# Two-layer graph attention: edge codes transposed by a DMA instead of by TensorE, with half of the branch flags on ScalarE

### What does this kernel compute?

```python
def _L0_gnn_ref(node_features, adjacency_matrix, W, b_W, a_vec, b_a):
    h = node_features @ W.T + b_W
    a1, a2 = (a_vec[:D_OUT], a_vec[D_OUT:])
    e = (h @ a1)[:, None] + (h @ a2)[None, :] + b_a[0]
    e = jnp.where(e > 0, e, 0.2 * e)
    scores = jnp.where(adjacency_matrix > 0, e, jnp.float32(NEG_INF))
    attention = jax.nn.softmax(scores, axis=1)
    return attention @ h
...
def _L1_gnn_ref(X, A, W_fc, b_fc, w_att, b_att):
    H = X @ W_fc + b_fc
    scores = (H @ w_att[:d])[:, None] + (H @ w_att[d:])[None, :] + b_att
    alpha = jax.nn.softmax(jnp.where(A > 0, scores, NEG_INF), axis=1)
    return alpha @ H
x = _layernorm(x + _L0_gnn_ref(x, adj, ...), axis=-1)
x = _layernorm(x + _L1_gnn_ref(x, adj, ...), axis=-1)
```

### What was edited?

The byte of an edge now carries a one-bit flag in a place that the four quarters can share: VectorE shifts and ors the four quarters into one row of codes (`make_codes`), and a DMA transpose of 16-bit elements, issued on SyncE's queue between the loads of the adjacency quarters, writes the words (`turn_words`). A 16-bit element holds two neighbouring sources, so nodes are dealt to tiles by even and odd index, and TensorE reads its stationary operand from the masks with a step of two bytes (`stationary`), in layer 1 too. `pack` and `copy_words` are gone. The branch flags of quarters 2 and 3 are made by ScalarE with Sign (`make_signs`), those of quarters 0 and 1 by VectorE in one instruction. Edge work on each engine runs one tile further ahead. Several small buffers now share storage.

```diff
+    adj_v = adj.rearrange("(k p e) (q c) -> e k p q c", p=P, e=2, q=QUARTERS)
+    x_chunks = x.rearrange("(c k p e) d -> c p k (e d)", k=XT // 2, p=P, e=2)
...
+        edges = sb("edges", [P, QUARTERS, CH], U8)
+        codes = sb("codes", [P, 2, CH], U8)
+        words = sb("words", [P, 2, QK, P], U16)
+        masks = sb("masks", [P, 2, 2, TILES // 2, 2 * P], U8)
...
+        def stationary(mask, j):
+
+            return mask[:, j // 2, :].rearrange("p (i e) -> p i e", e=2)[:, :, j % 2].bitcast(F8)
...
+            def feed(q, n, u=0):
+                sp.wait_ge(present_made, 4 * (2 * u + n - 1) + q + 1)
+                sp.dma_start(adj_in[:, q, :], adj_v[n % 2, ds(u + n // 2, 1), :, q, :].rearrange(
+                    "o p c -> p (o c)")).then_inc(adj_landed[q], 16)
...
+            def turn_words(n, u=0):
+                t, b = 2 * u + n, n % 2
+                sp.wait_ge(codes_made, t + 1)
+                if n >= 2:
+                    sp.wait_ge(masks_made, t - 1)
+                    sp.wait_ge(words_stored[b], 16 * (u + n // 2))
+                sp.sem_inc(sp_passed, 1)
+                sp.dma_start_transpose(words[:, b], codes[:, b, :].bitcast(U16)).then_inc(words_turned[b], 16)
...
+            def store_words(n, u=0):
+                t, b = 2 * u + n, n % 2
+                sp.wait_ge(words_turned[b], 16 * (u + n // 2 + 1))
+                sp.dma_start(row(words_dram, t), words[:, b].rearrange("p k i -> p (k i)")).then_inc(
                     words_stored[b], 16)
...
+            def iteration(n, u=0, fed=True, turned=True, stored=True):
+                if stored:
+                    store_words(n + 1, u)
+                if n >= 2:
+                    residual(n, u)
+                if fed:
+                    feed(0, n + 4, u)
+                    feed(1, n + 4, u)
+                if turned:
+                    turn_words(n + 2, u)
+                if fed:
+                    feed(2, n + 4, u)
+                    feed(3, n + 4, u)
+                if n >= 2:
+                    store_xh(n - 2, u)
...
+                nc.scalar.copy(s2_row[:, ds(c * XC, XC)].rearrange("p (k i e) -> p k e i", k=XT // 2, e=2),
+                               s2_ps[b].rearrange("p (k e i) -> p k e i", k=XT // 2, e=2)).then_inc(s2_copied, 1)
...
+            def make_present(q, n, u=0):
+                t = 2 * u + n
                 act.wait_ge(adj_landed[q], 16 * t + 16)
-                if nth:
-                    act.wait_ge(edges_made, 4 * t - 4 + q + 1)
+                if n:
+                    act.wait_ge(edges_low if q < 2 else edges_high, t)
                 act.sem_inc(act_passed, 1)
 
-                nc.scalar.activation(present[:, q, :].bitcast(F8), adj_in[:, q, :], ACT.Sigmoid,
+                nc.scalar.activation(present[:, q, :].bitcast(FLAG), adj_in[:, q, :], ACT.Sigmoid,
                                      bias=sig_bias[:, 0:1], scale=64.0, saturate=False).then_inc(present_made, 1)
 
+            def make_signs(q, n, u=0):
+                t = 2 * u + n
+                if n:
+                    act.wait_ge(codes_made, t)
+                act.sem_inc(act_passed, 1)
+                nc.scalar.activation(edges[:, q, :].bitcast(I8), s2_row[:, q * CH:(q + 1) * CH], ACT.Sign,
+                                     bias=neg_thr[:, ds(t, 1)]).then_inc(signs_made, 1)
...
-            def copy_words(t, b, half, free=None):
-                act.wait_ge(packed, 2 * t + half + 1)
-                if free is not None:
-                    act.wait_ge(masks_made, t - 1)
-                    act.wait_ge(words_stored[b], 16 * free)
-                nc.scalar.copy(words[:, b, half],
-                               pack_ps[half][:, 0:JQ * WORDS].rearrange("p (j w) -> p j w", w=WORDS)).then_inc(
-                    words_made, 1)
...
+            P_, S_ = make_present, make_signs
+            flags_beside = (
+                ((P_, 0, 1), (P_, 1, 1)), ((S_, 2, 1), (P_, 2, 1)), ((S_, 3, 1), (P_, 3, 1)),
+                ((P_, 0, 2), (P_, 1, 2)), ((S_, 2, 2), (P_, 2, 2)), ((S_, 3, 2), (P_, 3, 2)),
+                ((P_, 0, 3), (P_, 1, 3)), ((S_, 2, 3), (P_, 2, 3)))
             for n in range(NG):
...
+            def iteration(n, u=0, last=False):
+                copy_acc(n - 1, u)
+                if n >= 3:
+                    copy_x1T(n - 2, u)
                 if not last:
-                    make_present(t + 2, 0, 1)
-                copy_words(t + 1, 1 - b, 0, free)
-                if not last:
-                    make_present(t + 2, 1, 1)
-                copy_words(t + 1, 1 - b, 1, free)
-                copy_x1T(t - 1)
-                if not last:
-                    make_present(t + 2, 2, 1)
-                    make_present(t + 2, 3, 1)
-
-
-            iteration(2, 0, 1, older=False)
+                    make_present(0, n + 3, u)
+                    make_present(1, n + 3, u)
+                    make_signs(2, n + 3, u)
+                    make_present(2, n + 3, u)
+                    make_signs(3, n + 3, u)
+                    make_present(3, n + 3, u)
+                if n == 2:
+                    copy_x1T(0)
...
+            def make_branch(n, u=0):
+                t = 2 * u + n
+                if n:
+                    dve.wait_ge(codes_made, t)
+                nc.vector.tensor_scalar(edges[:, 0:2, :].rearrange("p q c -> p (q c)"), s2_row[:, 0:2 * CH],
                                         thr[:, ds(t, 1)], NEG_BYTE, ALU.is_gt, ALU.add).then_inc(
                     branch_made, 1)
 
-            def make_edges(t, q):
-                dve.wait_ge(branch_made, 4 * t + q + 1)
-                dve.wait_ge(present_made, 4 * t + q + 1)
-                nc.vector.scalar_tensor_tensor(branch[:, q, :].bitcast(U32), present[:, q, :].bitcast(U32), 1,
-                                               branch[:, q, :].bitcast(U32), ALU.logical_shift_right,
-                                               ALU.bitwise_and).then_inc(edges_made, 1)
-                if q % 2:
-
-                    dve.wait_ge(edges_made, 4 * t + q + 1)
-                    nc.vector.scalar_tensor_tensor(branch[:, q - 1, :].bitcast(U32), branch[:, q - 1, :].bitcast(U32), 2,
-                                                   branch[:, q, :].bitcast(U32), ALU.logical_shift_right,
-                                                   ALU.bitwise_or).then_inc(pairs_made, 1)
+            def make_edges_low(n, u=0):
+                t = 2 * u + n
+                dve.wait_ge(branch_made, t + 1)
+                dve.wait_ge(present_made, 4 * t + 2)
+                to = edges[:, 0:2, :].rearrange("p q c -> p (q c)").bitcast(U32)
+                nc.vector.tensor_tensor(to, present[:, 0:2, :].rearrange("p q c -> p (q c)").bitcast(U32), to,
+                                        ALU.bitwise_and).then_inc(edges_low, 1)
+
+            def make_edges_high(n, u=0):
+                t = 2 * u + n
+                dve.wait_ge(signs_made, 2 * t + 2)
+                dve.wait_ge(present_made, 4 * t + 4)
+                to = edges[:, 2:4, :].rearrange("p q c -> p (q c)").bitcast(U32)
+                nc.vector.scalar_tensor_tensor(to, to, POS_BITS,
+                                               present[:, 2:4, :].rearrange("p q c -> p (q c)").bitcast(U32),
+                                               ALU.bitwise_xor, ALU.bitwise_and).then_inc(edges_high, 1)
+
+            def make_codes(n, u=0):
+                t, b = 2 * u + n, n % 2
+                dve.wait_ge(edges_low, t + 1)
+                dve.wait_ge(edges_high, t + 1)
+                of = edges[:, :, :].rearrange("p (h o) c -> p o h c", o=2).bitcast(U32)
+                nc.vector.scalar_tensor_tensor(of[:, 0], of[:, 1], 2, of[:, 0], ALU.logical_shift_left,
+                                               ALU.bitwise_or).then_inc(pairs_made, 1)
+                dve.wait_ge(pairs_made, t + 1)
+                if n >= 2:
+                    dve.wait_ge(words_turned[b], 16 * (u + n // 2))
+                nc.vector.scalar_tensor_tensor(codes[:, b, :].bitcast(U32), of[:, 0, 0], 4, of[:, 0, 1],
+                                               ALU.logical_shift_right, ALU.bitwise_or).then_inc(codes_made, 1)
...
             def unpack(src, dst, odd):
 
-                to = dst.bitcast(U16).rearrange("p (h e j) i -> p h e j i", h=PAIRS, e=2)
-                for k in range(DIGITS):
-                    for e in range(2):
-                        left = 6 - 4 * k - 2 * e - odd
-                        last = nc.vector.tensor_scalar(
-                            to[:, :, e, :, WORDS * k:WORDS * (k + 1)], src, abs(left), MASK,
-                            ALU.logical_shift_left if left >= 0 else ALU.logical_shift_right, ALU.bitwise_and)
+                for q in range(QUARTERS):
+                    left = 6 - 2 * q - odd
+                    last = nc.vector.tensor_scalar(
+                        dst[:, QK * q:QK * (q + 1)].rearrange("p k i -> p (k i)").bitcast(U16),
```

(170 more changed lines are left out.)

170 lines of the change are left out of this document (69 added, 101 removed).

### What did one profiled run look like?

The page is one execution under the profiler, slowest core; times in us unless marked ns, Lnnn a source line. Parts: engine busy times, 40 slices in busy tenths (PEclk is TensorE's granted clock), DMA queues, the critical chain, the costliest instruction groups (busy, mean ns, idle before and its releaser), DMA issues.

```text
span 1611.2 us, 41218 instructions
## 1 busy us (share of the span) xinstructions
PE 1509.2 (94%) x14760; PEld 1298.7 (81%) x14760; DVE 1353.1 (84%) x3073; ACT 716.3 (44%) x734; POOL 187.7 (12%) x360
## 2 busy tenths in 40 slices
PE   7267999999999999999999999997699999999998
PEld 5146888888888888888888888886488888888887
DVE  4898999999999999999999999996776666666665
ACT  4556666666566666656666666661300000000000
POOL 0352000000000000000000000001411101101011
PEclk9679999999999999999999999999799999999999
DMA  5435878777787877778787777864121121111120
GB/s 178 173 136 180 318 275 322 282 303 297 285 320 276 323 280 299 302 281 321 277 320 283 295 306 279 322 260 125 46 60 57 52 57 53 56 57 52 55 59 23
DMA packets 110532, 332.12 MB, mean 206 GB/s; under 512 B 11312, under 2 KB 61360, under 8 KB 77744
## 3 DMA queue, kind: packets, MB, share of 16 engines
q1 hardware_dynamic: 108352, 327.20, 54.5%
q10 hardware_dynamic: 2160, 4.66, 0.9%
HBM read 302.46 MB, written 29.36 MB: 206 GB/s over the span
## 4 chain that ended last, share of the span: by engine, by line
DVE 40%; PE 31%; issue 14%; ACT 8%; POOL 4%; DVEq 1%; DMA 0%; ACTq 0%; POOLq 0%
PE psum L1097 28%; DVE branch L588 11%; DVE masks L697 9%; DVE branch L595 8%; ACT present L423 7%; POOL rstd L899 3%; DVE total L728 2%; DVE guarded L733 1%; DVE pre L738 1%; DVE bn L740 1%; DVE num L730 1%; PE psum L1002 1%; DVE rden L736 1%; PE psum L964 1%; POOL veps L897 1%
## 5 line engine op out<-in xcount | busy, mean ns | idle before, releaser
L1002 PE MATMUL psum<-wts_neg,masks 128*128 128x258 f16 x3968 | 889.2, 273 | 2.0 <-DVE masks L697 2.0
L1002 PE MATMUL psum<-wts_pos,masks 128*128 128x258 f16 x3968 | 889.3, 273 | 0.0
L423 ACT ACTIVATE present<-adj_in,sig_bias 128x2048 fp8e4<-128x2048 int32 x256 | 505.7, 1999 | 35.3 <-DVE branch L595 32.8
L1097 PE MATMUL psum<-wts_pos,masks 128*128 128x258 f16 x3968 | 443.7, 273 | 0.0
L1097 PEld LDWEIGHTS psum<-wts_pos,masks 128*128 128x128 fp8e4 x3968 | 386.0, 97 | 57.5
L1002 PEld LDWEIGHTS psum<-wts_neg,masks 128*128 128x128 fp8e4 x3968 | 388.8, 98 | 52.3 <-issue 2.7
L1002 PEld LDWEIGHTS psum<-wts_pos,masks 128*128 128x128 fp8e4 x3968 | 386.9, 98 | 48.9
L588 DVE TENSOR_SCALAR branch<-s_row,thr 128x2048 uint8<-128x2048 f32 x256 | 322.2, 1279 | 0.0
L697 DVE TENSOR_SCALAR masks<-words 128x1024 uint16<-128x1024 uint16 x768 | 274.0, 425 | 52.6 <-PE psum L1097 47.0
L553 ACT COPY acc<-psum 128x258 f32<-128x258 f32 x64 | 24.0, 375 | 422.0 <-PE psum L1097 420.3
L897 POOL TENSOR_TENSOR veps<-mv,eps 128x1 f32<-128x1 f32 x128 | 24.3, 190 | 1301.1 <-DVE mv L742 1301.1
(11 more groups left out here) (124 smaller groups left out, 862.1 us busy)
## 6 DMA issues: line engine op xcount, KB each, us to landing
adj_in<-in_adj SPq DMA_DIRECT2D x252, 1024.0 KB, 6.9
words_dram<-words SPq DMA_DIRECT2D x64, 256.0 KB, 7.9
present<-words_dram SPq DMA_DIRECT2D x64, 256.0 KB, 2.6
xh_dram<-xh SPq DMA_DIRECT2D x64, 128.0 KB, 1.7
masks<-in_x SPq DMA_DIRECT2D x16, 256.0 KB, 3.7
adj_in<-in_adj ACTq DMA_DIRECT2D x4, 1024.0 KB, 4.8
x_res<-in_x SPq DMA_DIRECT2D x64, 64.0 KB, 7.3
adj_in<-xh_dram SPq DMA_DIRECT2D x8, 512.0 KB, 7.2
```

Of the source, the lines that this page charges most:

```text
L423: nc.scalar.activation(present[:, q, :].bitcast(F8), adj_in[:, q, :], ACT.Sigmoid, bias=sig_bias[:, 0:1], scale=64.0, saturate=False).then ...
L1002: last = nc.tensor.matmul(acc_ps[b][kind][:, 0:COLS], masks[:, b, kind, j, :].bitcast(F8), wts[:, j, :], start=(n == 0), stop=(n == TILES ...
L1097: last = nc.tensor.matmul(acc_ps[b][0][:, 0:COLS], mask1(t, b)[:, j, :].bitcast(F8), wts_pos[:, j, :], start=(j == 0), stop=(j == TILES - 1))
```

### How fast was the old version?

| | us |
|---|---|
| time, median of 3 (lowest to highest) | 1613.68 (1612.38 to 1615.83) |
| span of the profiled execution | 1611.2 |
| TensorE matmul busy | 1509.2 (94%) |
| TensorE weight load busy | 1298.7 (81%) |
| VectorE busy | 1353.1 (84%) |
| ScalarE busy | 716.3 (44%) |
| GpSimd busy | 187.7 (12%) |

### What happened to the run time?

Change in run time: -3.3%.

The changed kernel takes 1560.18 us (1559.13 to 1561.15), the kernel before 1613.03 us beside it: a ratio of 0.967 (95% interval 0.966 to 0.968), 53 us faster. The forecast was 1551 us.

A forecast was written before the change was run, and what follows sets the result against it. The prediction took TensorE to bound layer 0's tiles: 62 tiles save 1.1 us each, 68 us, the ramp costs 5 us and layer 1 stays, so 1613.7 - 68 + 5 = about 1551 us, range 1528 to 1625 us.

The forecast's parts named there:

- TensorE is the bound in layer 0.: Layer 0's tiles: TensorE, busy 158.67 of 160 us, sets the tile of 15.6 us; VectorE is busy 151.55, ScalarE 100.92.
- The packing costs 1.1 us per tile.: Layer 0's tiles: TensorE loses packing of 11.1 us in the window, 1.1 us per tile, which leaves 14.5 us.
- VectorE and ScalarE stay under 14.5 us.: Layer 0's tiles: VectorE goes from 14.8 to 12.9 us, ScalarE from 9.8 to about 13 us, both under 14.5.
- A stationary operand read with a step of two bytes loads as fast.: TensorE's operand loads: a two-byte step is as fast as packed, the condition for 14.5 us a tile.
- The transpose adds 0.7 us of DMA time.: DMA in layer 0's tiles: moving 256 KB adds 0.7 us to 12.0 us, giving 12.7 us, under 14.5.
- The rival of the prediction: DMA in layer 0: transpose takes 5 us a tile, DMA needs 17 us, kernel about 1700 us; slower at 0.19.
- The ramp costs 5 us.: Ramp: ScalarE gets more flags to make, charged at 5 us.
- the 68 forecast: Layer 0: some 62 tiles save 1.1 us each, 68 us.

### Why the forecast of the time held though its reason did not

**What made the kernel faster.** Two limits lay 0.4 us apart in a tile of layer 0, and the change lowered both. The loop of VectorE's instructions (masks, flags, edges, fold) set the tile at 15.64 us. TensorE stood behind it with 15.23 us, of which the packing was 0.78, and was held in each tile at the transposition of VectorE's normalised rows. The change took two of four branch flags off VectorE, and took the packing off TensorE; TensorE then sets the tile with 14.42 us. Each half was measured by itself. With the packing cut from 32 matmuls a tile to 2 in the kernel before, nothing changed (1613.2 us against 1612.7). With two of four flags cut to a sixteenth of their columns in the kernel before, it took 1588.1 us. In the changed kernel, with a plain copy in place of the transpose (1560.2 us), putting the packing matmuls back gave 1608.0 us, and putting the flags back on VectorE gave 1639.3 us, slower than the kernel before. So of 1.2 us a tile, 0.4 came from VectorE's relief, 0.8 from the packing's removal, and the second part was to be had only behind the first. That the forecast of 1551 us came near 1560 us is in part luck: the removal of TensorE's packing, which it took for the whole gain, is worth nothing without the relief of VectorE, which it counted as a side matter, and two errors of size ran against each other (below).

**"TensorE is the bound in layer 0."** This step, from which the prediction took its gain, failed. It rested on the busy share: 158.67 of 160 us for TensorE against 151.55 for VectorE. But the chain of work that ended last was VectorE 40% and TensorE 31%, and the latter was mostly layer 1; within the tiles of layer 0 that were looked at it held no TensorE step at all. TensorE's busy time looked full although it had slack: a product counts as busy for 0.27 us while a new one starts every 0.11 us, so that of a hold of 0.28 us in each tile only 0.12 us showed as idle. With VectorE out of the way TensorE did a tile in 15.23 us, not in the 15.5 that its busy time gave. VectorE, busy 95%, had almost no waits to give back (2.6 us recorded in 160): it was the engine with nothing to spare.

**"The packing costs 1.1 us per tile."** Mis-sized: the busy time of the group said 1.1; where TensorE sets the tile (the kernel before with flags cut, the changed kernel with the packing put back) the two packs of a tile take 0.78 us in the chain. The error was made good by another: the sum took 1.1 us from VectorE's 15.6 us, where it should have taken 0.78 us from TensorE's 15.23. Both ways lead to about 14.5 us, and 14.42 us was measured.

**"VectorE and ScalarE stay under 14.5 us."** Right: in a tile of 14.42 us VectorE is busy 12.7 to 12.9 and ScalarE 12.3 to 12.7 (140.82 and 137.01 of 160 us in one window, 143.63 and 141.03 in the next).

**"A stationary operand read with a step of two bytes loads as fast."** Right. The weight loads take 97 ns as before, and the part of layer 1 with 62 tiles took 443.4 us in both kernels.

**"The transpose adds 0.7 us of DMA time."** Mis-sized, without effect. From 640 to 800 us the DMA share went from 0.76 of 15.64 us (11.9 us) to 1.04 of 14.42 us (15.0 us): 3.1 us of packet time a tile. A plain copy at its place gives 0.95, 13.7 us, so by difference moving the bytes adds 1.8 us and transposing them 1.3 us more, in smaller packets (3408 under 512 B in 32 us, against 281). The time of the kernel was 1560.18 us with the transpose and 1560.21 us with the copy, so the 15.0 us, more than the tile's 14.42, held nothing up; packet times on one DMA engine overlap. The Trainium skill, page "Advanced Engine Details and Errata", section "X-Bar Transpose (TRN2)", says that transposing DMAs are as fast as regular ones. In time to land the trace agrees: from 640 to 672 us 7.9 us for the transpose, 8.1 us for the plain copy, and over 47 of each from 320 to 1000 us 7.3 and 7.9 us, both queued among adjacency loads; in DMA share it does not, by the 1.3 us. The rival of the prediction, a DMA that becomes the limit at 17 us a tile, did not come about.

**"The ramp costs 5 us."** Too little, and this is where the forecast of 1551 us and the measured 1560 part. The 62 tiles at 1.22 us are 76 us, 8 more than the 68 forecast. Against them stand some 25 us of losses where 5 had been charged. The ramp, ahead of these tiles, took 8.0 us more: ScalarE makes 16 flag passes among the halves of the weights where it made 8, and TensorE's waits for weight halves there went from 13.1 to 24.6 us (read from the traces; no run changed this). Then TensorE stood 12.0 us in its first full tile behind one small copy, which ScalarE had in line after six passes of 2 us and a wait of 1.6 us for VectorE's codes. The way into layer 1 took 4.4 us more, with TensorE waiting 9.6 us for the last normalised rows (5.6 us before). The first two tiles of layer 1 took 0.9 us more. 76 - 8 - 12 - 4 - 1 is 51, against 52 measured between the profiled executions; the kernel before had small waits in its first tiles too (its 62 tiles took 973.3 us, 15.70 each). Moving the one copy ahead gained 4.9 us, and a wait of 6.1 us for VectorE's rows took the place of the rest. What the best order of the ramp would give was not tried further.

### What carries over to other kernels?

When two engines are busy for over 90% of a stretch, read the chain of waits in one period of it before the busy shares: the engine whose steps close the loop sets the period, and the other one's relief is worth nothing until it has moved. Where the chain says "issue", look in the engine's timeline whether it was idle at all. Price a removed piece of work as the step that it takes in a chain, not as its group's busy time, and expect only the distance to the next limit from relieving the first. A deeper prefetch is paid for in the ramp: look at what stands in line ahead of the small steps there.

### What did the hardware show beside this?

GpSimd's addition of one column (128x1) took 190 ns on average in the kernel before. In the changed kernel, where VectorE's flag instruction of 4096 float elements now starts at about the same time, it takes 2.28 us. The two engines in one tile of the changed kernel (start us, us, engine, line):

```profile
651.10 2.35 DVE L622 TENSOR_SCALAR edges<-s_row,thr 128x4096 uint8<-128x4096 f32 x1
```

```profile
651.22 2.27 POOL L953 TENSOR_TENSOR veps<-mv,eps 128x1 f32<-128x1 f32 x1 [9.88 <-DVE mv L789]
653.58 0.55 POOL L955 TENSOR_TENSOR rstd<-veps,minus_half 128x1 f32<-128x1 f32 x1
```

The addition ends with VectorE's instruction, to within 0.04 us, and all 11 from 640 to 800 us take 2.28 us on average. With the flags of all four quarters made by VectorE, in two such instructions one after the other, the next GpSimd operation is drawn out too, from 0.55 to 2.54 us. The Trainium skill, page "GPSIMD Engine Reference", section "1. Specifications", says that GpSimd's interfaces to SBUF are shared with VectorE, and contended by VectorE instructions in a two-port mode or with two SBUF inputs; the trace agrees that the two engines contend, and no run here tells which of the two cases it was. It costs the changed kernel nothing in its steady tiles, where VectorE has other work before it needs the result.
